# Last attention layer of a gated cross-attention stack: score and value products of two units in turn over four quarters of TensorE, in a new order of the group

### What is the reference?

```python
def _L3_xattn_ref(x, context, Wq, Wk, Wv, Wo, bo):
    HEADS, DIM_HEAD = 16, 64
    q = x @ Wq                      # 128 -> 1024
    k = context @ Wk                # 96 -> 1024
    v = context @ Wv
    # split into 16 heads of 64
    sim = jnp.einsum('bhid,bhjd->bhij', q, k) * DIM_HEAD ** (-0.5)
    attn = jax.nn.softmax(sim, axis=-1)
    out = jnp.einsum('bhij,bhjd->bhid', attn, v)
    return out.reshape(B, Nq, 1024) @ Wo + bo
x = x + jnp.tanh(g_xattn[3]) * _L3_xattn_ref(_layernorm(x), ctx_768, ...)
```

### What was edited?

In the last attention the units go in pairs. `pair_scores(i, u)` does the scores of units u and u + 1, `pair_values(i, u)` their values, 32 products in one piece, the innermost loop going over the two units, so that successive products go to all four quarters of the array in turn (two matmul instructions on one quarter, then two on the next). The banks that are written are the same as before. The order of the group on TensorE becomes: turns 2 and 3 of group i-1, pair of scores 0, pair of values 2 of group i-1, value rows, projection of i-1, turns 0 and 1, pair of scores 2, pair of values 0, queries and keys of i+1. Units 2 and 3 of a group are so finished in the next group's pass, for the last group behind the loop. The projection goes into bank 7 in place of 6. The orders of VectorE and ScalarE follow, as the diff shows; the number of instructions on each engine stays what it was, but for some semaphore instructions. Layers 1 and 2, which share these functions, do the same as before.

```diff
@@ -942,7 +942,7 @@
     xg = x[:, 2 * i:2 * i + 2, :] if isinstance(i, int) else x[:, bass.ds(2 * i, 2), :]
-    at = ps[:, 6, 0:GT] if l == 3 else ps[:, 5, GT:2 * GT]
+    at = ps[:, 7, 0:GT] if l == 3 else ps[:, 5, GT:2 * GT]
     own(v.scalar_tensor_tensor(xg, at.rearrange("p (j d) -> p j d", d=D), gates[:, l:l + 1],
@@ -979,29 +979,25 @@
         return
+    scores(i, 0)
+    scores(i, 1)
+    if first:
+        add_offset()
     else:
-        weigh(i, 1)
-        scores(i, 2)
-        if not first:
-            add_group(i - 1)
-        weigh(i, 2)
-        scores(i, 3)
-        if more:
-            keys(i + 1)
-        weigh(i, 3)
-        outputs(i, 0)
-        if more:
-            scores(i + 1, 0)
-            weigh(i + 1, 0)
-            scores(i + 1, 1)
-        outputs(i, 1)
+        outputs(i - 1, 1)
+    weigh(i, 0)
+    weigh(i, 1)
     if not first:
-        def tile(q, h):
-            return q[:, 2 * (i - 1) + h, :] if isinstance(i, int) else \
-                q[:, bass.ds(2 * (i - 1) + h, 1), :].rearrange("p o d -> p (o d)")
-        own.wait()
-        for h in range(2):
-            own(v.bn_stats(tile(bst, h), tile(x, h)))
+        add_group(i - 1)
+    scores(i, 2)
+    scores(i, 3)
+    outputs(i, 0)
+    weigh(i, 2)
+    weigh(i, 3)
+    if more:
+        keys(i + 1)
+    if not first:
+        group_statistics(i - 1)
@@ -1014,11 +1010,6 @@
 keys(0)
-if l == 3:
-    scores(0, 0)
-    weigh(0, 0)
-    scores(0, 1)
-    add_offset()
 group(0, first=True)
@@ -1033,6 +1024,8 @@
     divide(NG - 1)
+else:
+    outputs(NG - 1, 1)
 add_group(NG - 1)
@@ -1461,20 +1454,23 @@
     if l == 3:
-        values(i)
+        if not first:
+            probT(i - 1, 2)
+            probT(i - 1, 3)
+            outputs(i - 1, 1)
+        expo(i, 0)
+        values(i, (0, 1))
         expo(i, 1)
+        values(i, (2, 3))
         probT(i, 0)
+        probT(i, 1)
+        outputs(i, 0)
         expo(i, 2)
-        probT(i, 1)
         if more:
-            queries(i + 1)
+            queries(i + 1, (0, 1))
         expo(i, 3)
-        probT(i, 2)
-        outputs(i, 0)
         if more:
-            expo(i + 1, 0)
-        probT(i, 3)
-        outputs(i, 1)
+            queries(i + 1, (2, 3))
         return
@@ -1493,10 +1489,13 @@
 if l == 3:
-    expo(0, 0)
-    with s.Fori(0, NG - 1) as i:
+    group(0, True, first=True)
+    with s.Fori(1, NG - 1) as i:
         group(i, True)
     group(NG - 1, False)
+    probT(NG - 1, 2)
+    probT(NG - 1, 3)
+    outputs(NG - 1, 1)
     return
@@ -1853,17 +1852,26 @@
                                 t["k"][r:r + 32, :, lo:lo + S], start=True, stop=True)
-    else:
-        r = 64 * (u % 2)
-        for c in range(2):
-            for k in range(4):
-                ch = 4 * (u // 2) + k
-                for hh in range(2):
+    ins.then_inc(sem("s_mm"), 1)
+def pair_scores(i, u):
+    pe.wait_ge(sem(f"s_sub_{l}"), UNITS * i + (u + 2))
+    if u == 0:
+        pe.wait_ge(sem(f"q_ready_{l}"), 4 * (i + 1))
+        pe.wait_ge(sem(f"k_ready_{l}"), nkk * (i + 1))
+    apart()
+    for c in range(2):
+        for k in range(4):
+            ch = 2 * u + k
+            for hh in range(2):
+                for r in (0, 64):
                     lo = S * (2 * hh + c)
-                    ins = pe.matmul(ps[64 * hh:64 * hh + 64, u % 2, S * (2 * k + c):S * (2 * k + c) + S],
+                    ins = pe.matmul(ps[64 * hh:64 * hh + 64, r // 64, S * (2 * k + c):S * (2 * k + c) + S],
                                     t["q"][r:r + 64, ch, lo:lo + S], t["k"][r:r + 64, ch, lo:lo + S],
                                     start=True, stop=True)
-    ins.then_inc(sem("s_mm"), 1)
+                    if c == 1 and k == 3 and hh == 1:
+                        ins.then_inc(sem("s_mm"), 1)
@@ -1896,18 +1904,25 @@
         return
+def pair_values(i, u):
+    pe.wait_ge(sem("pT_ready"), UNITS * i + (UB[l] + u + 2))
+    if u == 0:
+        pe.wait_ge(sem(f"v_ready_{l}"), 4 * i + 4)
+    else:
+        pe.wait_ge(sem(f"o_half_{l}"), 4 * i + 2)
+        pe.wait_ge(sem(f"o_other_{l}"), 4 * i + 2)
     apart()
...
             for c in range(2):
-                r = 64 * c
-                pt = t["pt"][r:r + 64, u % 2, k, 64 * hh:64 * hh + 64]
-                h = 2 * (4 * (u // 2) + k) + u % 2
-                q = 64 * (u % 2)
-                o = ps[q:q + 64, 4 + c, P * k + S * hh:P * k + S * hh + S]
-                ins = pe.matmul(o, t["v"][r:r + 64, hh, d * h:d * h + d], pt, start=True, stop=True)
-    if u % 2:
-        ins.then_inc(sem(f"av_mm_{l}"), 1)
+                for q in (0, 64):
+                    r = 64 * c
+                    pt = t["pt"][r:r + 64, q // 64, k, 64 * hh:64 * hh + 64]
+                    h = 2 * (2 * u + k) + q // 64
+                    o = ps[q:q + 64, 4 + c, P * k + S * hh:P * k + S * hh + S]
+                    ins = pe.matmul(o, t["v"][r:r + 64, hh, d * h:d * h + d], pt, start=True, stop=True)
+    ins.then_inc(sem(f"av_mm_{l}"), 1)
@@ -1955,29 +1970,24 @@
         return
+    if not first:
+        turn(i - 1, 2)
+        turn(i - 1, 3)
+    pair_scores(i, 0)
+    if not first:
+        pair_values(i - 1, 2)
+    else:
+        pe.wait_ge(sem("offset_ready"), l - 1)
     value_rows(i)
-    scores(i, 2)
+    if not first:
+        pe.wait_ge(sem(f"v_ready_{l}"), 4 * i + 3)
+        project_out(i - 1)
     turn(i, 0)
-    pe.wait_ge(sem(f"v_ready_{l}"), 4 * i + 4)
-    if not first:
-        project_out(i - 1)
-    values(i, 0)
     turn(i, 1)
-    scores(i, 3)
+    pair_scores(i, 2)
+    pair_values(i, 0)
     if more:
         queries_keys(i + 1)
-    values(i, 1)
-    turn(i, 2)
-    if more:
-        scores(i + 1, 0)
-    if l == 3:
-        pe.wait_ge(sem(f"o_half_{l}"), 4 * i + 2)
-        pe.wait_ge(sem(f"o_other_{l}"), 4 * i + 2)
-    values(i, 2)
-    turn(i, 3)
-    if more:
-        scores(i + 1, 1)
-    values(i, 3)
@@ -1988,10 +1998,7 @@
 queries_keys(0)
-if l == 3:
-    scores(0, 0)
-    scores(0, 1)
-if l > 1:
+if l == 2:
     pe.wait_ge(sem("offset_ready"), l - 1)
@@ -2008,6 +2015,11 @@
     outputs_T(NG - 1)
+else:
+    turn(NG - 1, 2)
+    turn(NG - 1, 3)
+    pair_values(NG - 1, 2)
+    pe.wait_ge(sem(f"x_added_{l}"), NG)
 project_out(NG - 1)
...
```

More of the change, by code:

```diff
@@ L1414, in probT, with queries @@
                            ).then_inc(sem("pT_ready"), 1)
-                def queries(i):
+                def queries(i, js=range(4)):
                     if l == 3:
-                        for j in range(4):
+                        for j in js:
                             s.wait_ge(sem(f"q_mm_{l}"), 4 * i + (j + 1))
@@ L1431, in queries, with values @@
                     ins.then_inc(sem(f"q_ready_{l}"), 1)
-                def values(i):
+                def values(i, js=range(4)):
                     if l == 3:
-                        for j in range(4):
+                        for j in js:
                             s.wait_ge(sem(f"v_mm_{l}"), 4 * i + (j + 5))
@@ L1926, in project_out @@
                     for hh in range(2):
-                        o = ps[:, 6, P * hh:P * hh + P] if l == 3 else ps[:, 5, GT + P * hh:GT + P * hh + P]
+                        o = ps[:, 7, P * hh:P * hh + P] if l == 3 else ps[:, 5, GT + P * hh:GT + P * hh + P]
                         n = WIN[l] // P
```

### What did one profiled run look like?

The page is one execution under the profiler, slowest core; times in us unless marked ns, Lnnn a source line. Parts: engine busy times, 40 slices in busy tenths (PEclk is TensorE's granted clock), DMA queues, the critical chain, the costliest instruction groups (busy, mean ns, idle before and its releaser), DMA issues.

```text
span 1198.8 us, 22952 instructions
## 1 busy us (share of the span) xinstructions
PE 847.0 (71%) x8147; PEld 691.8 (58%) x8150; DVE 712.7 (59%) x1737; ACT 440.8 (37%) x961; POOL 271.0 (23%) x310
## 2 busy tenths in 40 slices
PE   1336346057995693999856799928999999729981
PEld 0215132045774682677636699926777777629870
DVE  5866868964565335676675356565566666463334
ACT  1441419113443352355414433313434443206550
POOL 1000000000000572344300577500000000007771
PEclk9659677577996796899957899967999999658995
DMA  7300000006001118100001111180000000001114
GB/s 202 90 1 1 1 0 1 0 1 159 1 1 36 36 54 220 40 1 0 1 0 36 34 48 48 38 233 3 2 1 0 0 0 1 27 12 54 50 52 120
DMA packets 72964, 48.05 MB, mean 40 GB/s; under 512 B 19546, under 2 KB 65636, under 8 KB 72900
## 3 DMA queue, kind: packets, MB, share of 16 engines
q1 hardware_dynamic: 64484, 31.80, 9.9%
q0 software_dynamic: 6464, 13.25, 3.5%
q10 hardware_dynamic: 1952, 2.15, 0.6%
HBM read 33.74 MB, written 13.43 MB: 39 GB/s over the span
## 4 chain that ended last, share of the span: by engine, by line
PE 57%; DVE 25%; POOL 5%; issue 4%; DMA 4%; ACT 4%; ACTq 0%; DVEq 0%; POOLq 0%; SPq 0%; another core or an unknown queue 0%
PE ps L2071 8%; PE ps L2085 5%; PE ps L1595 5%; PE ps L1854 4%; PE ps L1932 3%; PE ps L1607 3%; PE ps L1879 3%; PE ps L1809 3%; POOL rows_y L544 3%; PE ps L1819 3%; PE ps L1892 2%; POOL arena L539 2%; PE ps L1908 2%; PE ps L1838 2%; PE ps L1863 2%
## 5 line engine op out<-in xcount | busy, mean ns | idle before, releaser
L539 POOL DMA_INDIRECT arena<-rows_x,row_in x101 | 99.3, 983 | 242.9 <-DVEq L1211 213.0
L2071 PE MATMUL ps<-arena 128*128 128x128 f32 x1120 | 148.1, 282 | 0.6 <-ACT arena L1533 0.4
L2071 PEld LDWEIGHTS ps<-arena 128*128 128x128 f32 x1120 | 137.6, 197 | 2.1 <-ACT arena L1533 0.6
L2085 PE MATMUL ps<-arena 128*128 x808 | 110.7, 280 | 8.2 <-DVE arena L1174 8.0
L544 POOL DMA_INDIRECT rows_y<-arena,row_out x101 | 105.3, 1043 | 41.1 <-issue 24.1
L2085 PEld LDWEIGHTS ps<-arena 128*128 128x128 f32 x808 | 99.2, 193 | 13.6 <-issue 13.4
L1160 DVE COPY arena<-arena 128x644 f32 (+1 forms) x101 | 61.0, 604 | 71.7 <-DVE arena L1174 30.2
L1595 PE MATMUL ps<-q,onesb 128*128 128x256 bf16 x482 | 69.2, 284 | 48.5 <-DVEq L854 48.5
L1607 PE MATMUL ps<-ident,xh 128*128 128x128 f32 x128 | 37.1, 449 | 85.1 <-DVE xh L600 69.0
L1413 ACT COPY arena<-ps 128x512 f32<-128x512 f32 (+1 forms) x96 | 49.3, 514 | 119.0 <-PE ps L1879 118.9
L880 DVE TENSOR_REDUCE arena<-ps 128x8 f32<-128x512 f32 (+1 forms) x96 | 57.6, 600 | 58.3 <-PE ps L1854 52.7
(11 more groups left out here) (296 smaller groups left out, 1727.9 us busy)
## 6 DMA issues: line engine op xcount, KB each, us to landing
arena<-rows_y SPq DMA_DIRECT2D x20, 256.0 KB, 4.6
arena<-in_L_ffn_w SPq DMA_DIRECT2D x2, 2048.0 KB, 9.2
arena<-in_L_ffn_w SPq DMA_DIRECT2D x16, 256.0 KB, 6.8
rows_x<-xh SPq DMA_DIRECT2D x3, 1024.0 KB, 5.1
rows_x<-zero SPq DMA_DIRECT2D x1, 2560.0 KB, 9.9
arena<-in_L_ffn_gate_proj SPq DMA_DIRECT2D x8, 256.0 KB, 5.0
arena<-in_L_ffn_up_proj SPq DMA_DIRECT2D x8, 256.0 KB, 4.9
arena<-in_L_ffn_down_proj SPq DMA_DIRECT2D x1, 2048.0 KB, 10.0
```

Source lines behind the costliest of these rows:

```text
L539: g.indirect_dma_start(xq[:, q % XS, :], None, rows_x, bass.IndirectOffsetOnAxis(row_in[:, q:q + 1], 0)).then_inc(sem(f"xq_loaded{q % XS}" ...
L2071: ins = pe.matmul(ps[:, 2 * m + s_ % 2, P * f:P * f + P], wst[:, s_ % 4, lo:lo + P], xqT[:, s_ % 2, :], start=True, stop=True)
L2085: ins = pe.matmul(ps[:, 4 + s_ % 2, 0:P], hT[:, s_ % 2, f, :], w2[:, P * f:P * f + P], start=(f == 0), stop=(f == NF - 1))
```

### How long did it take before?

| what | before |
|---|---|
| median of three runs | 1204.11 us (1203.08 to 1208.45) |
| profiled execution: time | 1200.54 us |
| profiled execution: span of its instructions | 1198.8 us |
| busy, share of the span: TensorE matmul / weight load | 847.0 us (71%) / 691.8 us (58%) |
| VectorE / ScalarE / GpSimd | 712.7 us (59%) / 440.8 us (37%) / 271.0 us (23%) |
| granted TensorE clock, mean over the span | 0.834 of full speed |
| chain that ended last: TensorE / VectorE | 57% / 25% |
| 64 x 64 score products (L1863) | 1024 instructions, 821.7 to 1019.8 us |
| 64 x 64 value products (L1908) | 1024 instructions, 830.0 to 1030.1 us |

### What did the forecast say?

TensorE was taken as busy but for one 0.45 us wait per 26.13 us group, its small products using two quarters. Period 21.7 us and the ends save 32 us: 1168.5, plus 3.6 for the median, forecast 1172 us; range 1164 to 1194.

### What happened to the run time?

The edit saved 2.8% of the run time.

| what | before | after |
|---|---|---|
| median, 4 runs each | 1203.59 us (1201.05 to 1208.45) | 1169.94 us (1168.04 to 1171.56) |
| ratio, 95% interval | | 0.9715 (0.9681 to 0.9750) |
| profiled execution: time / span | 1200.54 / 1198.8 us | 1170.46 / 1168.7 us |
| a group in the steady loop | 26.13 us | 21.78 us |
| granted clock in the steady groups | 1.00 | 1.00 |

The change saves 33.7 us by the medians; 32 were forecast, from 1204.11 to 1172.

The account below looks back on a forecast made before the run.

Parts of the forecast that it names:

- Pair of units: Two units' 64 weight loads over four quarters of TensorE's array: 0.93 us in place of 1.87, saving 3.75 us per group.
- A: The forecast itself, 1172 us, within 1164 (period at the floor) to 1178 (period 22.5 us); chance 0.68.
- C: Four quarters work, but TensorE is fed only three starts per 58 ns: pair 1.24 us, total 1181 to 1182; chance 0.12.
- B: Each pair of units on TensorE still takes 1.87 us, period 24.5 us, total 1194 us; chance 0.10.
- two passes each per 58 ns: Assumed rate of each of the four array quarters inside a pair, giving 16 x 58 ns = 0.93 us for 64 loads.
- Changes of form: TensorE's alternations of small and full-size products fall from 12 to 4 per group, about 0.14 us each: 1.1 us saved.
- the wait of 0.45: TensorE's one wait per group that the profile names, 0.45 us before the change, was to go.
- TensorE's own sum: TensorE's steps of one group added without waits: 20.5 us, taken as the floor of the period.
- What is late next: Walk of the engines' queues through the new group: VectorE's copies of k come last, period 21.7 us against 26.13.
- Cover: VectorE's two weighs ahead of the turns end at 7.7 us, wanted at 9.4: 1.7 us of cover.
- the head's half clock: Both first pairs 3.7 us and q 5.6 us at half clock; second group's pair of scores starts at about 846.0.
- D: Granted clock falls around TensorE's waits in the k part: slower than before, 1214 us with 12 us per group; chance 0.05.

### Why was the prediction right?

- **Pair of units: 0.93 us forecast, and 1.07 with full-size work behind it; 0.98 to 1.02 and 1.05 to 1.09 measured.** The lower bound was the right one to take: 64 loads in 1.02 us are 3.6 starts per 58 ns, nearer the four of A than the three of C, whose pair takes 1.24. B, two quarters at a time with each pair at 1.87 us, is excluded by this and by the run that makes two quarters of it. B's price was too high, though: that run took 1186.6 us, where B had 1194. No run shows the term "two passes each per 58 ns" of the forecast's sum; what the runs show is two weight loads and two matmul instructions for each product (1024 of each for the 512 score products, L1863 before and L1870 after) and a pair's 64 loads 16 ns apart on average (1.02 us / 64), not the order in which one product's instructions follow each other.
- **Changes of form, 8 x 0.14, and the wait of 0.45: 1.55 forecast per group, 2.16 measured** as the new order alone. Undersized by 0.6, and the term of 0.14 for each change doesn't hold everywhere: the value rows got no shorter without one. What the sum lacked is the overlap at the seams of units that now stand side by side, which the forecast put at nothing.
- **TensorE's own sum: 20.5 forecast, 21.0 measured** (the period where no wait is left). Value rows took 3.85 (892.45 to 896.30) and not 3.57, the projection 3.64 and not 3.53, the four pairs together 4.14 and not 4.00; the turns took 0.1 less. This miss of 0.5 did no harm, since VectorE's queue sets the period and not this sum.
- **What is late next: right in name and size.** Forecast were 21.7 us and a wait of about 0.6 for VectorE's copies of k; measured 21.78 and 0.64. The walk had the second pair of scores at 10.4 (measured 10.57), VectorE's maxima of it at 11.6 (11.78), the copies of k at 18.1 (18.2), each within 0.2. add_group was due at 9.7 and came at 9.9.
- **Cover.** The extra work ahead of add_group cost nothing. "Every 0.3 us adds 2 us to the whole" held up to one reduction: 0.6 us per group, and 0.6 measured, 4.3 in the stage.
- **Head and tail: the head's half clock was oversized.** From the first pair of scores to the second group's: forecast 846.0 - 821.7 = 24.3, measured 846.78 - 824.48 = 22.3 us. The clock stood at 0.93 and 0.73 in the two windows and not at half throughout, so q took 4.08 us and not 5.6. Six periods gave 0.7 back (130.9 for 130.2); from group 7's pair to the last add_group it was 29.4 (977.68 to 1007.12) for 29.6. So the stage is 33.6 us shorter than before (182.6 us from 824.48, 216.2 from 821.7), for 32 forecast. In this execution it began 2.8 us later. It need not be the change's doing: with the same layers ahead of it, the stage began anywhere from 821.5 to 825.0 us in the profiled executions of the changed kernel and its variants.
- **The total: part luck.** The forecast for the profiled execution was 1168.5 us, and 1170.46 was measured, 30.1 below before: the stage's 33.6, less the 2.8 of its later start and 0.7 behind it. The 3.6 us that the forecast added, since the median before lay above its profiled execution, stand for no mechanism, and after the change the median lies 0.5 below. So the nearness of the forecast to the measured median, 1172 and 1169.94, is in part luck; the stage's 33.6 us for 32 forecast is what bears the prediction out.
- **D: right for this kernel, but the fall was nearer than I had it.** The clock stays at 1.00. My case against D was that no wait is over 0.6 us. The runs with added work put the margin at 0.6 to 1.2 us of VectorE's time, no more, and with it used up each group loses 1.9 us more to the clock. A walk whose waits had come out 1.2 us too short would have met it, and the range, 22 us wide above the forecast, would have been needed (1188 us).

### What carries over to other kernels?

Here small products that fill a quarter of TensorE's array went to four quarters at once when successive products changed the quarter: 64 loads in 1.02 us, where two quarters at a time took 1.76. Four loads in a row on one quarter did no harm (1170.89 us against 1169.94), and eight lost all of the gain (1209.3 us). After such a gain, walk the queues of the other engines through the new period: the next limit lay 0.6 us behind, and the idle engine, ScalarE, could take it over. Judge a change by its own stage as well as by the total, since the granted clock of later instructions that no edit touched can differ from kernel to kernel: here the gate's products took 4.35 us at a clock of 0.84, or 7.00 at 0.50.

### What the hardware did that was not expected

- 64 weight loads of 64 columns and their 64 matmul instructions in 1.05 us, 16 ns from one load's start to the next on average, where inside a unit of before, with two quarters, it was 28 ns ((0.89 - 0.13) / 27, rows 4): starts in four quarters came closer.
- Eight loads in a row on one quarter held the three others back: 2.30 us for the pair that takes 1.05 us in turn, slower than two quarters at a time (1.76 us); a window of 58 ns touches 7 weight loads there, against 14.
- A wait of 1.24 us once in 22 us left TensorE's granted clock at 1.00; one of 1.82 us was followed, in five of six groups, by 3 to 7 us at 0.50. The gate's products of the layer behind took 7.00 us at 0.50 or 4.35 at 0.84, though no edit touched them; why is open.
